# A two-layer convolution block on eight cores: the order around the first column maximum

## The chip, the cores and the metric

The kernel runs on the 8 cores of one Trainium2 chip. Each core computes one of the 8 images of the batch and nothing is exchanged between cores. A core has five engines that run their own instruction lists and wait for each other on semaphores: TensorE (PE in the profile, with its weight loads as PEld), VectorE (DVE), ScalarE (ACT), GpSimd (POOL), and SyncE (SP), which here only issues DMAs (SPq). The metric is the device time of the slowest core, in microseconds (us), as the median over runs.

## The reference

```python
def layer0(x):                                   # on the group-normalised x
    qkv = einsum('oc,bchw->bohw', qkv_w, x)      # 384 x 256 weights
    q = softmax(q, axis=head_dim) * scale
    k = softmax(k, axis=positions)               # over all 16384 positions
    context = einsum('bhdn,bhen->bhde', k, v / N)
    out = einsum('bhde,bhen->bhdn', context, q)
    y = einsum('oc,bchw->bohw', conv_w, out) + conv_b
    return instance_norm(y) * gamma + beta
x = x + layer0(_gn(x))                           # _gn: groups of 8 channels
x = x + layer1(_gn(x))                           # 1x1 convolution, weights adapted by pooled x
```

x is (8, 256, 128, 128) in float32. The softmax of k runs over all positions of an image, so its maximum per column (per channel of k) is taken chunk by chunk, as a running maximum.

## The kernel before

One core holds its whole image in SBUF (`x_sb`), as two halves of 128 channels and 32 chunks of 512 positions; one chunk has `NT` = 4 tiles of 128 positions. The program has four stages:

1. Load. SyncE issues the pieces of x (line 329), and VectorE takes the statistics of every chunk as it lands (L1096). The group mean and variance come from small products with the matrix `group`. The last chunks of half 1 are the "late" part: L1109 makes their share, L828 multiplies it into `ps_eq` (column 0 the mean, column 1 the mean of squares, in PSUM), and VectorE then makes three small values. `TT[:, 1:2]` is the mean (L1112), `TT[:, 0:1]` is minus its square and is the bias of ScalarE's logarithm (L1114 to L624), and `NM[:, 1:2]` is minus the mean with the centre taken out (L1115). `NM` is what x is shifted by, in L1117 for chunk 0 and in `low_half` and ScalarE's `high` for others.
2. Chunks. For each chunk TensorE makes q and k for all positions (`project_half` for chunks 0 and 1, whose half-0 products run during the load, `project` for the rest), each product in three parts of split precision (`PARTS`: high by high, high by low, low by high). Then comes the softmax of k: VectorE reduces the four tiles to a maximum per lane and column (`maximum_k`, L1128, into `ctxm`), TensorE transposes it (`transpose_max`, L847), VectorE reduces over lanes and updates the running maximum (`running_max`, L1140, L1144), TensorE turns that into a row (`row_of_max`, L851), ScalarE copies the row (L667), VectorE adds it to k (L1152), ScalarE exponentiates (`exp_k`, L636), and `product_S` (L872) multiplies the exponentials with the tokens of x (`xt`, loaded at L338). Beside it q is shifted, exponentiated (L647), summed (L1170, L1174), scaled on GpSimd (L462), split into high (L653, ScalarE) and low (L467, GpSimd), and multiplied with itself by `gram_matrix` (L880).
3. The attention output is mixed into x (L953).
4. The second layer (L1053) with its store.

All order is written out by hand: each engine executes its list as it stands in the file, and waits where a `wait_ge` says. The places that matter here lie between the end of the load and the first `gram_matrix`:

- SyncE waits for the last piece of x (L367), then issues the tokens of chunks 0 and 1 (L338), the value weights (L370, semaphore `wv_in`), and small weights.
- TensorE, after the products of half 1 for chunk 0 and two tiles of chunk 1, transposes chunk 0's maximum, does two more tiles, transposes the running maximum, waits for `spread_ready` and `wv_in`, and makes `ps_vbias` from the value weights (L893). `warm(5)` then issues ten multiplications of the identity whose results are overwritten (L784), and `product_S(0)` follows.

`low(3, 1)` and `low_q(0)` on GpSimd (L473, L467) stand between the scaled q of chunk 0 and `gram_matrix(0)`.

Of the kernel before, what the change touches and what calls it, by code (L numbers as in the profile page):

```python
# [7 lines left out]
ALU = mybir.AluOpType  # L8
# [5 lines left out]
HID = HEADS * DH  # L14
GC = 8
T = 512
NT = T // P
# [11 lines left out]
def block_program(nc, x, x_tok, qkv_t, conv_t, vecs_in, w1_t, se1_t, se_w, out):  # L29
# [42 lines left out]
    with ctx:  # L72
# [3 lines left out]
        def sem(name):  # L76
            return ctx.enter_context(nc.semaphore(name))
# [12 lines left out]
        wT = wide[:, 0:NH * 3 * HID].rearrange("p (h o) -> p h o", h=NH)  # L90
# [53 lines left out]
        late_eq, most_eq, centre, middle, side_shift, side_eq = DEV, D2, MR, SVAR, DELTA, RS  # L144
# [71 lines left out]
        def final(n, o, cols):  # L216
            return (PS[:, 3, :] if cols.start else ring[n % 2 * NH + o])[:, cols]
        ps_gmean, ps_gvar, ps_centre, ps_eq = PS[:, 4, 0:1], PS[:, 5, 0:1], PS[:, 7, 256:257], PS[:, 6, 0:2]
# [8 lines left out]
        wqk_in, wv_in = [sem(f"wqk_in{h}") for h in range(NH)], sem("wv_in")  # L227
# [5 lines left out]
        most_ready, centre_ps, centre_ready, most_eq_ready, side_ready, late_eq_ready, eq_ps, bias_ready = (  # L233
            sem(n) for n in ("most_ready", "centre_ps", "centre_ready", "most_eq_ready", "side_ready", "late_eq_ready", "eq_ps", "bias_ready"))
# [3 lines left out]
        nm_ready, spread_ready, vbias_ps, vbias_ready = (  # L238
            sem(n) for n in ("nm_ready", "spread_ready", "vbias_ps", "vbias_ready"))
# [86 lines left out]
        def _(sp):  # L326
# [7 lines left out]
            def load_tokens(g):  # L334
                u = g % 2
                if g >= 2:
                    sp.wait_ge(S_ps, g - 1)
                sp.dma_start(xt_v[:, u, :, 0:C], x_tok[g]).then_inc(xt_in[u], 16)  # L338
# [26 lines left out]
                sp.dma_start(dst[:, js.start - off:js.stop - off, :], se_w[h][:, js, :]).then_inc(se_in[h], 16)  # L365

            sp.wait_ge(x_in[-1], 16)  # L367
            for g in range(2):
                load_tokens(g)
            sp.dma_start(wT[:, :, 2 * HID:], qkv_t[:, :, 2 * HID:]).then_inc(wv_in, 16)  # L370
            sp.dma_start(convT[:, :], conv_t).then_inc(wc_in, 16)
            sp.dma_start(vecs[:, :, :], vecs_in).then_inc(vec_in, 16)
            sp.dma_start(w1T[:, :, :], w1_t).then_inc(w1_in, 16)
# [400 lines left out]
        def _(pe):  # L774
# [11 lines left out]
            def project_half(g, h, tiles=range(NT)):  # L786
                for m, (a, b) in enumerate(PARTS):
                    if h == 0 and m == 0:
                        pe.wait_ge(wh_ready, 1)
                        pe.wait_ge(wl_ready, 1)  # L790
                        pe.wait_ge(xl_ready, g + 1)
                    elif h == 1 and g == 0:
                        if a == 0:
                            pe.wait_ge(wh_ready, 2)
                            pe.wait_ge(xl_dve if b else xh_dve, 1)
                        else:
                            pe.wait_ge(wl_ready, 2)
                    elif h == 1 and m == 0:
                        pe.wait_ge(xl_dve, 2)
                    for t in tiles:  # L800
                        last = mm(ps_qk[g][:, t, :], xhl[:, g, b, h, t * P:(t + 1) * P], wqk[:, a, h, :],
                                  start=False, stop=(h == 1 and m == len(PARTS) - 1 and t % 2 == 1))
                if h == 1 and t == NT - 1:
                    last.then_inc(qk_ps, 1)
# [40 lines left out]
            def transpose_max(g):  # L845
                pe.wait_ge(kmax_ready, g + 1)
                transpose(ps_kmax, k_max, ident[:, :]).then_inc(kmax_ps, 1)  # L847

            def row_of_max(g):
                pe.wait_ge(negmax_ready, g + 1)  # L850
                transpose(ps_krow, shifts[:, (g + 1) % 3, 0:1].to_broadcast([P, P]), ident[:, :]).then_inc(krow_ps, 1)  # L851
# [31 lines left out]
                last.then_inc(gram_ps, 1)  # L883

            project_half(0, 1)
            project_half(1, 1, range(NT // 2))
            transpose_max(0)
            project_half(1, 1, range(NT // 2, NT))
            row_of_max(0)
            pe.wait_ge(spread_ready, 1)  # L890
            pe.wait_ge(wv_in, 16)
            for h in range(NH):
# [175 lines left out]
        def _(dve):  # L1068
            v_ = nc.vector
# [39 lines left out]
            v_.scalar_tensor_tensor(late_eq[:, 1:2], late_eq[:, 0:1], late_eq[:, 0:1], mv[:, 1, 1, 1:2],  # L1109
                                    ALU.mult, ALU.add).then_inc(late_eq_ready, 1)  # L1110
            dve.wait_ge(eq_ps, 1)
            v_.tensor_copy(TT[:, 1:2], ps_eq[:, 0:1])  # L1112
            dve.drain()
            v_.scalar_tensor_tensor(TT[:, 0:1], TT[:, 1:2], -1.0, TT[:, 1:2], ALU.mult, ALU.mult).then_inc(bias_ready, 1)  # L1114
            v_.scalar_tensor_tensor(NM[:, 1:2], TT[:, 1:2], -1.0, centre[:, 1:2], ALU.mult, ALU.subtract).then_inc(nm_ready, 1)  # L1115
            dve.drain()
            v_.tensor_scalar(xhl[:, 0, 0, 1, :], x_sb[:, 0, 1, :], NM[:, 1:2], None, ALU.add).then_inc(xh_dve, 1)  # L1117
            dve.drain()
# [229 lines left out]
```

## Time and profile before

| | |
|---|---|
| median of 3 runs | 385.78 us (385.64 to 385.85) |
| the profiled execution, its own time | 385.97 us |
| its span on the slowest core | 384.0 us |
| spans of the 8 cores | 382.2 to 384.0 us |
| PE busy | 334.4 us, 87% |
| DVE busy | 306.2 us, 80% |
| POOL busy | 250.9 us, 65% |
| ACT busy | 244.1 us, 64% |

Busy shares are averages over four stages with different limits. The page follows core 4, one of the two slowest. Its time lines name an instruction by engine and line; a group such as "L801 x12" is twelve instructions in a row, and the bracket behind a row is the idle time before it and what ended that.

### The profile page before, as it was taken

Reading aid. Unit: us, or ns where it says so; the run is one execution under the profiler, and the core shown is the slowest. Engines: PE = TensorE matmul, PEld = TensorE weight load, DVE = VectorE, ACT = ScalarE, POOL = GpSimd, SP = SyncE. Lnnn points to the kernel's source line nnn. Section 1 sums busy time; section 2 is a strip of 40 time slices with the busy share of each in tenths; the row PEclk is TensorE's granted clock in tenths of the full one; section 3 lists DMA queues with packets and bytes.
Section 4 is the critical chain, followed back from the end, with each engine's and each line's share of the span. In section 5 each row is a group of like instructions: output and inputs, shape, how many; then the busy total and the mean of one; then the engine's idle time right before and its main releaser. Section 6 shows DMA issues by size and latency. Waiting matters only on the chain.

```text
span 384.0 us, 5962 instructions; the slowest of 8 cores (382.2 to 384.0 us)
## 1 busy us (share of the span) xinstructions
PE 334.4 (87%) x2009; PEld 290.2 (76%) x2009; DVE 306.2 (80%) x552; ACT 244.1 (64%) x436; POOL 250.9 (65%) x227
## 2 busy tenths in 40 slices
PE   0003468999999999999999999999999999999996
PEld 0002167999999989998999978888887888888885
DVE  4678878998998889979898986788973777777775
ACT  1002745778888888888888835899983444444440
POOL 3000813789899998998899958999954454444541
PEclk9999869999999999999999999999999999999999
DMA  7999978546644555455654459686920455554546
GB/s 205 316 347 336 323 250 198 163 124 178 167 126 128 160 164 161 133 123 161 167 160 132 138 177 305 212 301 158 218 66 3 183 199 191 193 198 187 203 179 220
DMA packets 54190, 72.50 MB, mean 189 GB/s; under 512 B 6288, under 2 KB 38416, under 8 KB 52112
## 3 DMA queue, kind: packets, MB, share of 16 engines
q1 hardware_dynamic: 54160, 72.12, 61.4%
q8 instruction: 16, 0.26, 0.3%
q14 instruction: 14, 0.11, 0.1%
HBM read 47.47 MB, written 25.69 MB: 191 GB/s over the span
## 4 chain that ended last, share of the span: by engine, by line
PE 77%; SPq 11%; DMA 9%; DVE 1%; issue 1%; DVEq 0%; ACT 0%
PE PS L1053 23%; PE PS L839 19%; PE PS L872 13%; PE PS L953 12%; SPq L329 9%; DMA x_sb<-x 5%; PE PS L880 3%; DMA q_dram<-work 3%; DMA wide<-qkv_t 2%; PE PS L784 1%; PE PS L847 1%; PE PS L1030 1%; PE PS L851 1%; SPq L344 1%; SPq L338 1%
## 5 line engine op out<-in xcount | busy, mean ns | idle before, releaser
L839 PE MATMUL PS<-wqk,xhl 128*128 128x256 f32 x672 | 89.5, 285 | 0.0
L1053 PE MATMUL PS<-xhl,ws 128*128 128x512 f32 (+1 forms) x378 | 84.7, 386 | 0.0
L839 PEld LDWEIGHTS PS<-wqk,xhl 128*128 128x128 f32 x672 | 83.1, 188 | 0.0
L1053 PEld LDWEIGHTS PS<-xhl,ws 128*128 128x128 f32 x378 | 70.2, 188 | 14.3
L473 POOL TENSOR_TENSOR xhl<-work,xhl 128x512 fp32r<-128x512 f32 x58 | 74.7, 1289 | 6.5 <-ACT xhl L586 4.2
L565 POOL TENSOR_TENSOR xhl<-x_sb,xhl 128x512 fp32r<-128x512 f32 x32 | 41.8, 1308 | 49.8 <-ACT xhl L762 45.4
L762 ACT ACTIVATE xhl<-x_sb 128x512 fp32r<-128x512 f32 x62 | 39.1, 633 | 45.1 <-PE PS L1053 45.1
L872 PE MATMUL PS<-xt,work 128*128 128x258 f32 x256 | 64.9, 381 | 0.8 <-ACT work L636 0.8
L1304 DVE SCALAR_TENSOR_TENSOR x_sb<-PS,sm,x_sb 128x512 f32<-128x512 f32 (+1 forms) x65 | 46.0, 743 | 20.7 <-PE PS L1053 20.6
L586 ACT ACTIVATE xhl<-x_sb,sm 128x512 fp32r<-128x512 f32 x59 | 42.3, 716 | 11.5 <-PE PS L839 11.0
L872 PEld LDWEIGHTS PS<-xt,work 128*128 128x128 f32 x256 | 44.0, 191 | 7.1 <-ACT work L636 1.2
L1096 DVE BATCH_NORM_STATS2 bn<-x_sb 128x6 f32<-128x512 f32 x60 | 37.3, 682 | 12.1 <-DMA x_sb<-x 12.0
L462 POOL TENSOR_TENSOR work<-work,bn 128x512 f32<-128x512 f32 x32 | 33.6, 1051 | 20.3 <-DVE bn L1174 18.8
L591 ACT ACTIVATE work<-x_sb,sm 128x512 f32<-128x512 f32 x62 | 44.0, 710 | 0.2 <-POOL slot L473 0.2
L1260 DVE SCALAR_TENSOR_TENSOR x_sb<-PS,sm,x_sb 128x1024 f32<-128x1024 f32 (+2 forms) x23 | 38.2, 1697 | 5.3 <-PE PS L953 5.0
L467 POOL TENSOR_TENSOR qhl<-work,qhl 128x512 fp32r<-128x512 f32 x31 | 40.2, 1296 | 1.5 <-ACT qhl L653 1.5
L807 PE MATMUL PS<-mv,group 128*128 128x1 f32 x2 | 0.6, 348 | 34.3 <-DVE mv L1099 34.3
L1152 DVE TENSOR_TENSOR work<-PS,gram 128x512 f32<-128x512 f32 (+1 forms) x33 | 22.2, 675 | 6.1 <-ACT gram L667 5.7
L807 PEld LDWEIGHTS PS<-mv,group 128*128 128x128 f32 x2 | 0.5, 313 | 34.3 <-issue 34.3
L636 ACT ACTIVATE work<-work 128x512 f32<-128x512 f32 (+1 forms) x33 | 20.4, 621 | 8.1 <-DVE work L1152 8.1
L653 ACT ACTIVATE qhl<-work 128x512 fp32r<-128x512 f32 x31 | 19.2, 619 | 6.2 <-POOL work L462 6.1
L1128 DVE TENSOR_REDUCE ctxm<-PS 128x128 f32<-128x512 f32 x32 | 22.0, 688 | 0.7
(250 smaller groups left out, 570.7 us busy)
## 6 DMA issues: line engine op xcount, KB each, us to landing
xt<-x_tok SPq DMA_DIRECT2D x32, 512.0 KB, 4.7
x<-x_sb SPq DMA_DIRECT2D x31, 512.0 KB, 3.1
x_sb<-x SPq DMA_DIRECT2D x14, 1024.0 KB, 24.4
q_dram<-work SPq DMA_DIRECT2D x116, 64.0 KB, 3.4
work<-q_dram SPq DMA_DIRECT2D x8, 512.0 KB, 5.2
xt<-q_dram SPq DMA_DIRECT2D x6, 512.0 KB, 5.3
work<-se_w SPq DMA_DIRECT2D x4, 512.0 KB, 6.6
x_sb<-x SPq DMA_DIRECT2D x6, 256.0 KB, 23.8
```

The source lines that it names most:

```text
L467: gp.tensor_tensor(qhl_tok[:, g % 2, :, 1, :], q_tok[:, g % 2, :, :], qhl_tok[:, g % 2, :, 0, :].bitcast(F32), ALU.subtract).then_inc(ql_r ...
L473: gp.tensor_tensor(operand(g, 1, h), x_mid[:, MID[LOWS.index((g, h))], :], operand(g, 0, h).bitcast(F32), ALU.subtract).then_inc(xl_ready, 1)
L565: gp.tensor_tensor(xhl[:, b, 1, h, :], x_sb[:, n, h, :], xhl[:, b, 0, h, :].bitcast(F32), ALU.subtract).then_inc(x1l_pool, 1)
L586: sc.activation(tiles(g, operand(g, 0, h)), by_tile(g, x_sb[:, g, h, :]), ACT.Identity, bias=NM[:, h:h + 1]).then_inc(xh_ready, 1)
L591: sc.activation(tiles(g, x_mid[:, MID[LOWS.index((g, h))], :]), by_tile(g, x_sb[:, g, h, :]), ACT.Identity, bias=NM[:, h:h + 1])\
L762: sc.activation(xhl[:, n % 2, 0, h, :], x_sb[:, n, h, :], ACT.Copy).then_inc(x1h_ready, 1)
L839: last = mm(ps_qk[g % 2][:, t, :], operand(g, b, h)[:, t * P:(t + 1) * P], wqk[:, a, h, :], start=(n == 0), stop=(n == len(PARTS) * NH - 1))
L872: last = mm(ps_S[g], e_tok[:, g % 2, t, :], xt_v[:, g % 2, t, :], start=(t == 0), stop=(t == NT - 1))
L953: last = mm(mixed_banks(2 * n + c, 1, h)[:, 0, :], MThl[:, a, h * P:(h + 1) * P], q_pairs[n][:, c, b, :], start=(m == 0), stop=(m == len(P ...
L1053: last = mm(final(n, o, cols), WS[:, a, h, o * P:(o + 1) * P], parts[:, b, h, cols], start=(h == halves[0] and m == 0), stop=(h == halves[ ...
L1260: v_.scalar_tensor_tensor(x_sb[:, c:c + size, h, :], mixed_banks(c, size, h), A[:, h:h + 1], x_sb[:, c:c + size, h, :], ALU.mult, ALU.add) ...
L1304: v_.scalar_tensor_tensor(x_sb[:, n, o, cols], final(n, o, cols), DD[:, o:o + 1], x_sb[:, n, o, cols], ALU.add, ALU.add).then_inc(ring_use ...
```

## The change

Three edits, all between the end of the load and the first chunks:

```diff
             sp.wait_ge(x_in[-1], 16)
+            sp.dma_start(wT[:, :, 2 * HID:], qkv_t[:, :, 2 * HID:]).then_inc(wv_in, 16)
             for g in range(2):
                 load_tokens(g)
-            sp.dma_start(wT[:, :, 2 * HID:], qkv_t[:, :, 2 * HID:]).then_inc(wv_in, 16)
             sp.dma_start(convT[:, :], conv_t).then_inc(wc_in, 16)
...
             project_half(0, 1)
-            project_half(1, 1, range(NT // 2))
             transpose_max(0)
-            project_half(1, 1, range(NT // 2, NT))
+            project_half(1, 1, range(1))
             row_of_max(0)
+            project_half(1, 1, range(1, NT))
             pe.wait_ge(spread_ready, 1)
...
             dve.wait_ge(eq_ps, 1)
-            v_.tensor_copy(TT[:, 1:2], ps_eq[:, 0:1])
-            dve.drain()
-            v_.scalar_tensor_tensor(TT[:, 0:1], TT[:, 1:2], -1.0, TT[:, 1:2], ALU.mult, ALU.mult).then_inc(bias_ready, 1)
-            v_.scalar_tensor_tensor(NM[:, 1:2], TT[:, 1:2], -1.0, centre[:, 1:2], ALU.mult, ALU.subtract).then_inc(nm_ready, 1)
+            v_.scalar_tensor_tensor(NM[:, 1:2], ps_eq[:, 0:1], -1.0, centre[:, 1:2], ALU.mult, ALU.subtract).then_inc(nm_ready, 1)
+            v_.tensor_scalar(TT[:, 0:1], ps_eq[:, 0:1], ps_eq[:, 0:1], -1.0, ALU.mult, ALU.mult).then_inc(bias_ready, 1)
             dve.drain()
```

On TensorE, between the last warm-up of the load stage and the vbias products. `wqk,xhl` are the projection products, `ctxm` chunk 0's maximum, `shifts` the running maximum, `wide,bn` the products with the value weights:

```order
-L801 MATMUL PS<-wqk,xhl 128x256 x18
-L847 MATMUL PS<-ident,ctxm 128x128
-L801 MATMUL PS<-wqk,xhl 128x256 x6
-L851 MATMUL PS<-ident,shifts 128x128
+L801 MATMUL PS<-wqk,xhl 128x256 x12
+L847 MATMUL PS<-ident,ctxm 128x128
+L801 MATMUL PS<-wqk,xhl 128x256 x3
+L851 MATMUL PS<-ident,shifts 128x128
+L801 MATMUL PS<-wqk,xhl 128x256 x9
 L893 MATMUL PS<-wide,bn 128x128 x2
```

Six products of chunk 1 no longer stand ahead of the first transpose, and nine instead of none stand between the second transpose and the products with the value weights.

On SyncE's queue, behind the wait for the last piece of x. `wide<-qkv_t` is a load of projection weights, the one of shape 128x2x128 the value weights; `xt<-x_tok` are the tokens:

```order
 L332 DMA wide<-qkv_t 128x256
+L368 DMA wide<-qkv_t 128x2x128
 L338 DMA xt<-x_tok 128x4x256 x2
-L370 DMA wide<-qkv_t 128x2x128
 L371 DMA convT<-conv_t 128x256
```

One issue moves ahead of two. On VectorE one instruction of the three goes, with the drain behind it, and the other two change places. ScalarE's and GpSimd's lists are unchanged.

## Rows read from the trace of the kernel before

**Rows 1.** Spans and granted clock by core, us from first to last instruction.

```profile
core 1: 384.0 us, clock 0.986
core 4: 384.0 us, clock 0.987
```

**Rows 2.** Chain that ended last, core 4: start us, us, what.

```profile
57.94 6.82 DMA wide<-qkv_t
...
74.19 2.87 PE PS L839 x24
```

**Rows 3.** Time line of PE on core 4: start us, us, instructions, idle before.

```profile
60.34 1.71 PE L801 MATMUL PS<-wqk,xhl 128*128 128x256 f32 x12
...
63.10 0.27 PE L847 MATMUL PS<-ident,ctxm 128*128 128x128 f32 x1
...
63.99 0.32 PE L851 MATMUL PS<-ident,shifts 128*128 128x128 f32 x1
64.89 0.68 PE L893 MATMUL PS<-wide,bn 128*128 128x128 f32 x4 [0.58 <-DMA wide<-qkv_t]
...
66.53 1.04 PE L872 MATMUL PS<-xt,work 128*128 128x258 f32 x4
...
71.52 0.71 PE L880 MATMUL PS<-qhl 128*128 128x256 f32 x4
```

**Rows 4.** Time line of DVE on core 4, same columns.

```profile
58.81 0.16 DVE L1112 COPY sm<-PS 128x1 f32<-128x1 f32 x1 [0.48 <-PE PS L828]
59.05 0.16 DVE L1114 SCALAR_TENSOR_TENSOR sm<-sm 128x1 f32<-128x1 f32 x1
...
59.38 0.49 DVE L1117 TENSOR_SCALAR xhl<-x_sb,sm 128x512 fp32r<-128x512 f32 x1
...
62.16 0.68 DVE L1128 TENSOR_REDUCE ctxm<-PS 128x128 f32<-128x512 f32 x1
63.41 0.29 DVE L1140 TENSOR_REDUCE shifts<-PS 128x1 f32<-128x128 f32 x1 [0.58 <-PE PS L847]
```

**Rows 5.** Time lines of ACT and POOL on core 4, same columns.

```profile
59.25 0.26 ACT L624 ACTIVATE sm<-PS,sm 128x1 f32<-128x1 f32 x1 [4.87 <-DVE sm L1114]
65.39 0.63 ACT L636 ACTIVATE work<-work 128x512 f32<-128x512 f32 x1 [0.76 <-DVE work L1152]
...
70.07 1.30 POOL L467 TENSOR_TENSOR qhl<-work,qhl 128x512 fp32r<-128x512 f32 x1
```

**Rows 6.** Time line of PE on core 1, same columns.

```profile
60.56 1.72 PE L801 MATMUL PS<-wqk,xhl 128*128 128x256 f32 x12
...
65.82 0.68 PE L893 MATMUL PS<-wide,bn 128*128 128x128 f32 x4 [1.30 <-DMA wide<-qkv_t]
67.46 1.04 PE L872 MATMUL PS<-xt,work 128*128 128x258 f32 x4
...
72.30 0.64 PE L880 MATMUL PS<-qhl 128*128 128x256 f32 x4
```

**Rows 7.** Time line of PE on core 0, same columns.

```profile
62.66 0.32 PE L851 MATMUL PS<-ident,shifts 128*128 128x128 f32 x1
62.82 0.62 PE L893 MATMUL PS<-wide,bn 128*128 128x128 f32 x4
...
70.17 0.71 PE L880 MATMUL PS<-qhl 128*128 128x256 f32 x4 [0.32 <-POOL qhl L467]
```

**Rows 8.** First two token loads, core 4: issue ns, first and last start; issue to landing.

```profile
L338 SPq DMA_DIRECT2D xt<-x_tok x2: 618/649/680, 56.6 to 57.3; - x2
...
DMA to landing us min/median/max: 5.8/6.2/6.7
```

**Rows 9.** Stretches of core 4: us, busy by engine (instructions), PEclk, DMA share, GB/s.

```profile
51.00:53.00 2.00, 1.37 (x6) 1.40 (x7) 1.44 (x3) 2.00 (x3) 0.00 (x0) 0.50 1.03 248
53.00:56.00 3.00, 3.00 (x21) 3.00 (x19) 2.48 (x5) 1.38 (x2) 0.19 (x1) 0.70 0.70 248
```

**Rows 10.** The same view of core 1.

```profile
64.00:66.00 2.00, 0.70 (x5) 0.44 (x4) 1.87 (x4) 0.69 (x2) 1.07 (x4) 1.00 0.82 193
```

## The prediction

> **What bounds the kernel now.** I read the spans by core first [rows 1]: cores 1 and 4 end last, both at 384.0, and the execution's own time is 385.97, so 1.97 us lie outside the span. Its time is 0.19 above the median of the runs shown, 385.78. The clock is 0.986 and 0.987, so nothing is to be had there. Then the chain that ended last, core 4, at the place of the change [rows 2]: it runs over the load of the value weights, issued at 57.94 and landed 6.82 later, at 64.76, and from there on PE alone. From the first `gram_matrix` (L880) on PE has next to no gap in the chunk loop, where 24 projection products take 2.87 us. So what the change is worth is read from one number per core: the start of L880. Behind it the rest of the program took 384.0 - 71.52 = 312.5 us on core 4 [rows 1, 3] and 384.0 - 72.30 = 311.7 on core 1 [rows 1, 6]. I take this tail as unchanged, with that 0.8 as its spread.
>
> Which wait ends last ahead of L880 differs between cores. On core 1 PE stood 1.30 us for the value weights, did ten warm-ups, and ran from L872 at 67.46 to L880 at 72.30 without a wait: 4.84 us [rows 6]. On core 0 there was no wait for the weights, and L880 waited 0.32 for GpSimd's L467, the low part of q [rows 7]. Core 4 is between: 0.58 for the weights, then 71.52 - 66.53 = 4.99 from L872 to L880, so 0.15 over the bare 4.84, since L467 ended only at 70.07 + 1.30 = 71.37 [rows 3, 5]. So there are two chains: PE's own, which on some cores holds the DMA, and one over DVE, ACT and POOL that starts at chunk 0's maximum. The change works on both.
>
> **The late mean and bias.** Before, L1112 starts at 58.81, L1114 at 59.05, and L1117, the first user of `NM`, at 59.38 [rows 4]. Two small instructions that don't need each other and one drain fill 59.38 - 59.05 = 0.33. After, just that is left behind 58.81: L1117 (now L1115) starts at 59.14, 0.24 earlier. The drain between L1112's end (58.97) and L1114 is 0.08, so the second small instruction, now the bias, ends at 59.14 - 0.08 = 59.06 where the first of the pair ended at 59.21: 0.15 us by which L624 starts earlier than 59.25 [rows 4, 5]. A VectorE instruction that reads PSUM both as tensor and as per-lane scalar stands in no row. The nearest are the one-element copy from PSUM, 0.16, and the 128-column reduction from PSUM, 0.29 [rows 4]. It is one element, so I take 0.16; at 0.29 both gains fall by 0.13. All of this is on the path: the 0.24 reaches the maximum, the 0.15 reaches PE through the scaled weights.
>
> **Chunk 0's maximum.** VectorE starts L1128 at 62.16 before, now at 61.92. PE's twelve products of chunk 0 end at 60.34 + 1.71 = 62.05 before and 61.89 now, so they don't hold it [rows 3, 4]. It ends at 62.60. Before, the transpose L847 stood behind six products and started at 63.10, 0.26 after the maximum was there (62.84); now it starts at once, at 62.65. PE pays with idleness: its twelve products are issued by about 60.34 - 0.15 + 12 x 0.12 = 61.63 (0.12 is 2.87 / 24 [rows 2]), so it stands 1.02 us where it had work before. From L847 to L851 it was 63.99 - 63.10 = 0.89, through VectorE's two reductions, which start when L847 ends (L1140 at 63.41). L847 now finds PE empty and takes the 0.32 of L851 in place of 0.27, so this is 0.94, and L851 comes at 63.59 and not 63.99 [rows 3, 4]. Three products (0.36) fill part of it. So everything behind the row is 0.40 us earlier on ACT, DVE and POOL: exp_k (L636) at 64.99 to 65.62 and L467's end at 70.97 and not 71.37 [rows 5]. The maximum of chunk 1 needs the nine products that now come late: they are issued by 64.83 (below) and the last ends near 65.1. VectorE comes to it behind the shift of k, which ends as L636 starts (64.99), and the shift of q, which like L1128 has 512 columns and takes under 0.68 [rows 4, 5]: near 65.5. This cover is thin, 0.4 us; where it is gone the second chain loses what is over.
>
> **The nine products.** They now follow L851. The next product may start 0.16 behind it (62.66 to 62.82 on core 0 [rows 7]), at 63.75, and nine of 0.12 end at 64.83. Only then can L893 start, against 64.89 before on core 4 with the wait for the weights. From L893 to L872 it is 66.53 - 64.89 = 1.64 [rows 3], of which ten warm-ups are most; L872 is at 66.47. Its exponentials have been there since 65.62, 0.85 before. Then 4.84 to L880: 71.31, or 71.25 if L893 directly behind products saves the 0.06 of a cold start. POOL is ready at 70.97. So PE has become the bound, at 71.28, and the 0.40 on the other chain is given back down to 71.52 - 71.28 = 0.24.
>
> **The value weights.** Issued first, they start at 56.6 on core 4, where L338's first issue stood [rows 8]. No row shows a load that is first in the queue and this small. Above it is bounded by the first token load, 512 KB, 5.8 us to landing [rows 8]: 62.4. PE asks for them at 64.83. So the wait goes away on every core, whatever the exact value, and what is late next is PE's own list. On core 4 it hid nothing more, as worked out. On core 1 all is 60.56 - 60.34 = 0.22 later than on core 4, so L880 comes at 71.50 and not 72.30, 0.80 earlier; on core 0 the same working gives 0.2. What is behind in the queue pays: the two token loads start 0.7 us later. The second landed 6.7 after its issue at 57.3 [rows 8], so 64.0, now 64.7, or 65.4 if it also gives way to the 128 KB. L872 needs the first at 66.5, and chunk 1's at 71.7. Cover 1 us or more, price nothing. The later loads of small weights keep their place, and no issue behind them moves against PE.
>
> **A rule against this change.** PE's idle time grows from small pieces to one of 1.02 and one of about 0.2 to 0.4 within 2 us. On core 1 a stretch of 2 us with PE busy for only 0.70 kept the clock at 1.00 [rows 10]. The Trainium skill, TensorE: Matmul & The Clock Gate, section "HAM oscillation — how this bites in real kernels", says that idle gaps between bursts can put TensorE back to half its clock each time. By the trace the new gap is shorter than one that was survived; by the rule a longer gap would cost, and this one is a rival below.
>
> **The rivals.**
> 1. *Larger gain.* The slowest core is in most executions one like core 1, where the last piece of x lands late and the weights wait 1.3. The run shown has its tail at 311.7, the shortest of the two; with core 4's tail core 1 would have ended at 384.8. Then the gain is 0.6 to 0.8 of 385.78: 385.0. Against it: core 4, without such a wait, was as slow.
> 2. *Nothing.* The bias instruction takes 0.29 from PSUM, or chunk 1's late products hold the second chain, or a core without a wait for the weights ends last through a slow spill: the 0.24 shrinks to 0 to 0.1. 385.7 to 385.9.
> 3. *Slower: the clock falls in the gap of 1.02 ahead of L847.* When it fell during the load, it stayed at the lower level (0.50, 1.2 GHz) from before 51.00 until 1.8 us into the stretch from 53.00 (0.70 is 60% at 0.50) [rows 9], with work from 51.6 on: some 3.2 us of work at half clock, 1.6 us lost. With the 0.24 off: 385.78 + 1.6 - 0.24 = 387.1. It decides where the clock falls in that gap at all, on the slowest core alone. Against it stands [rows 10].
> 4. *Slower: the token load.* If `product_S(0)` came to wait for tokens, they would have to land over 2 us later than worked out. Price 0.5 to 1: 386.3 and more. Only heavy contention could do it.
>
> **How the numbers follow.** Core 4 would end at 384.0 - 0.24 = 383.76, core 1 at 383.2, or at 384.0 with core 4's tail against 384.8 before. With 1.97 outside and 0.19 for the median: 383.76 + 1.97 - 0.19 = 385.54. I say 385.5. Chances: the forecast (385.2 to 385.7) 0.50, rival 1 0.18, rival 2 0.22, rival 3 0.03, rival 4 and other disturbance 0.07. The measurement of this kernel tells about 0.2%, 0.77 us, from no change, so faster is below 385.01 and slower above 386.55. Most of rival 1 lies at that edge: faster 0.15, same 0.77, slower 0.08. The range reaches from rival 1 with the tail's spread, 384.7, to rival 2 with the spread of an execution, 386.2.
>
> **What would show it.** On PE after the change there is no wait for the value weights on any core; L847 some 0.45 earlier, behind an idle piece near 1 us ended by L1128; L851 0.4 earlier; L893 directly behind nine products; L872 without idle time; L880 without a wait for L467, 0.24 earlier than its old distance from the first L801 on cores without a wait, and 0.8 on one like core 1. On DVE L1115 0.24 earlier behind the small products. The granted clock stays 1.00 there. The prediction is wrong if L880 still waits for L467, if the clock falls, or if the tail behind L880 changes by more than 0.8 us.

## The result, and the profile after

| | kernel before | changed kernel |
|---|---|---|
| median | 385.85 us | 384.47 us |
| ratio, 95% interval | | 0.9967 [0.9955, 0.998] |
| measured again in another session | 385.87 us | 384.96 us |
| ratio there | | 0.9977 [0.9963, 0.9992] |
| profiled execution: time, span | 385.97, 384.0 us | 384.42, 382.5 us |

In this document every median, ratio and mean over cores is of fast executions only, since some executions are in a slower state, at 407 to 432 us.

The changed kernel is 0.9 to 1.4 us faster. The prediction said 385.5 us with a range from 384.7, so the first median, 384.47, fell below its range; the second, 384.96, lies inside it. The direction was right and the size, 0.28 below 385.78, was a factor of three to five too small. The second comparison, with more executions, puts the effect at 0.9 us or 0.23%.

The spans by core of the changed kernel, in the view of [rows 1]:

```profile
core 1: 380.9 us, clock 0.991
core 4: 381.5 us, clock 0.986
core 5: 382.5 us, clock 0.987
```

The slowest core is now 5. Its TensorE time line at the place of the change, which answers to [rows 3]:

```profile
57.95 0.38 PE L828 MATMUL PS<-sm,group_late 128*128 128x2 f32 x2 [0.33 <-DVE sm L1109]
58.20 1.58 PE L784 MATMUL PS<-ident 128*128 128x128 f32 x12
59.80 1.70 PE L801 MATMUL PS<-wqk,xhl 128*128 128x256 f32 x12
62.28 0.33 PE L847 MATMUL PS<-ident,ctxm 128*128 128x128 f32 x1 [0.79 <-DVE ctxm L1126]
62.37 0.60 PE L801 MATMUL PS<-wqk,xhl 128*128 128x256 f32 x3
63.22 0.32 PE L851 MATMUL PS<-ident,shifts 128*128 128x128 f32 x1 [0.26 <-DVE shifts L1142]
63.30 1.32 PE L801 MATMUL PS<-wqk,xhl 128*128 128x256 f32 x9
64.46 0.61 PE L893 MATMUL PS<-wide,bn 128*128 128x128 f32 x4
64.90 1.28 PE L784 MATMUL PS<-ident 128*128 128x128 f32 x10
66.02 1.04 PE L872 MATMUL PS<-xt,work 128*128 128x258 f32 x4
...
70.86 0.64 PE L880 MATMUL PS<-qhl 128*128 128x256 f32 x4
```

Read it from L828, the last small product of the load stage, since x lands at another moment on every core and in every execution. TensorE idles 0.79 us ahead of L847 and 0.26 ahead of L851, has no wait at L893, none at L872 and none at L880. L880 starts 70.86 - 57.95 = 12.91 us behind L828. Over all eight cores that distance is 12.80 to 12.91 us; in the kernel before it was 13.01 to 13.69, with core 4 at 71.52 - 58.39 = 13.13, from this row:

```profile
58.39 0.38 PE L828 MATMUL PS<-sm,group_late 128*128 128x2 f32 x2 [0.41 <-DVE sm L1109]
```

VectorE on the same core, which answers to [rows 4] (each line number behind the edit is two lower than before):

```profile
58.38 0.16 DVE L1112 SCALAR_TENSOR_TENSOR sm<-PS,sm 128x1 f32<-128x1 f32 x1 [0.47 <-PE PS L828]
58.45 0.22 DVE L1113 TENSOR_SCALAR sm<-PS 128x1 f32<-128x1 f32 x1
58.76 0.49 DVE L1115 TENSOR_SCALAR xhl<-x_sb,sm 128x512 fp32r<-128x512 f32 x1
...
61.54 0.69 DVE L1126 TENSOR_REDUCE ctxm<-PS 128x128 f32<-128x512 f32 x1
62.65 0.29 DVE L1138 TENSOR_REDUCE shifts<-PS 128x1 f32<-128x128 f32 x1 [0.42 <-PE PS L847]
```

The instruction that reads PSUM twice takes 0.22 us, between the 0.16 and 0.29 of its bounds. From L1112 to the first user of `NM` it is 0.38 us and was 0.57. On GpSimd (answers to [rows 5]) L467 ends at 69.29 + 1.31 = 70.60, 0.26 before L880 starts. Where L880 does wait for L467, in the kernel before, it starts 0.14 to 0.15 behind L467's end, so the GpSimd chain is only 0.11 us ahead of TensorE here:

```profile
69.29 1.31 POOL L467 TENSOR_TENSOR qhl<-work,qhl 128x512 fp32r<-128x512 f32 x1
```

The value weights on core 5, by the view of one tile (`wide`), answering to [rows 8]. They land 3.5 us after their issue at 56.1, so at 59.6, nearly 5 us before L893. Over the eight cores it is 2.5 to 4.0.

```profile
L368 SPq DMA_DIRECT2D wide<-qkv_t x1: 678/678/678, 56.1 to 56.1; - x1
...
DMA to landing us min/median/max: 3.5/3.5/3.5
```

TensorE's clock over its idle pieces (core 5, same columns as [rows 9]):

```profile
60.00:62.00 2.00, 1.49 (x12) 1.28 (x11) 2.00 (x7) 1.44 (x3) 0.69 (x2) 1.00 0.93 270
62.00:64.00 2.00, 1.46 (x11) 1.26 (x12) 1.37 (x5) 0.54 (x2) 1.52 (x3) 1.00 0.92 282
```

It stays at 1.00 (2.4 GHz). So far all is as worked out, and it accounts for 0.2 us on most cores. The rest lies in the part that the prediction took as unchanged. In the chunk loop, 80 us behind the change, stands this in the kernel before (VectorE's time line, core 4, chunk 15 counted from 0; the expectations below call it chunk 16):

```profile
142.34 0.29 DVE L1140 TENSOR_REDUCE shifts<-PS 128x1 f32<-128x128 f32 x1 [0.17 <-PE PS L847]
143.06 0.15 DVE L1144 TENSOR_REDUCE shifts<-shifts 128x1 f32<-128x2 f32 x1 [0.43 <-issue]
```

and this in the changed kernel, same core and chunk:

```profile
140.82 0.29 DVE L1138 TENSOR_REDUCE shifts<-PS 128x1 f32<-128x128 f32 x1 [0.17 <-PE PS L847]
141.18 0.15 DVE L1142 TENSOR_REDUCE shifts<-shifts 128x1 f32<-128x2 f32 x1
```

"issue" is idle time that no semaphore explains. The update of the running maximum came 0.72 us behind the reduction before and 0.36 now. It is on the path: L851 waits for it. The starts of L851 from chunk 13 to 16 in the kernel before, core 4,

```profile
132.38 0.27 PE L851 MATMUL PS<-ident,shifts 128*128 128x128 f32 x1
...
137.70 0.27 PE L851 MATMUL PS<-ident,shifts 128*128 128x128 f32 x1
...
143.27 0.32 PE L851 MATMUL PS<-ident,shifts 128*128 128x128 f32 x1
...
148.65 0.27 PE L851 MATMUL PS<-ident,shifts 128*128 128x128 f32 x1
```

are 5.32, 5.57 and 5.38 us apart. In the changed kernel all three distances are 5.32. The shortest over the cores is 5.32 for every pair of chunks around this one, in both kernels, so the 0.25 + 0.06 lie at this place and nowhere else in the loop. The idle piece is there on every core of the kernel before, with 0.42 or 0.43 us, always in this chunk, and on no core of the changed one. I measure the loop from the start of the fourth L851 to the start of the last, 28 chunks on. The shortest over the cores was 148.87 us before and is 148.55 now; the mean over the cores was 149.33 and is 148.77. The means hold waits for the spill of q too, which differ from core to core. The same instruction in the same chunk on eight cores is not contention. The change took two entries, a copy and a drain, out of VectorE's list.

Counting all records of VectorE in the trace of the kernel before (drains and waits included), the "issue" pieces longer than 0.4 us stand ahead of records 315, 443 and 571 on every core, counted from 0 and 128 apart. All three stand directly behind a drain in the program's order. The one at record 443 is as long as the others though the instruction ahead of that drain takes 0.65 us:

```profile
188.40 0.65 DVE L1170 TENSOR_REDUCE qsum<-work 128x16 f32<-128x512 f32 x1
189.47 0.25 DVE L1174 RECIPROCAL bn<-qsum 128x16 f32<-128x16 f32 x1 [0.42 <-issue]
```

In the changed kernel, whose list is two entries shorter ahead of them, other instructions stand at these positions. Record 443 is the accumulation, with a wait and no drain between it and the reciprocal of 0.25 us, and 0.20 us of idle time are left (core 4):

```profile
186.62 0.25 DVE L1172 RECIPROCAL bn<-qsum 128x16 f32<-128x16 f32 x1
187.07 0.49 DVE L1178 SCALAR_TENSOR_TENSOR spare<-spare,alpha,PS 128x258 f32<-128x258 f32 x1 [0.20 <-issue]
```

Record 315 there is the wait behind a shift of q of 0.68 us, and no idle time is seen.

The profile's DMA section has two queues of the kind "instruction", which no line of the program issues. In the 0.9 us around the idle piece it reads (core 4 of the kernel before, 142.3 to 143.2; packets, MB, share):

```profile
q14 instruction: 1, 0.01, 6.9%
```

and over the whole span `q14 instruction: 14, 0.11`, 8 KB each. This packet explains nothing by itself: around the idle pieces ahead of records 443 and 571 no such packet starts (on core 4 the nearest start 3.20 us before record 443, 0.70 behind it, and 3.12 behind record 571).

Against a pause every 128 entries stands the Trainium skill, Runtime: NRT & Kernel Launch, section "Instruction fetch mechanics": an engine's list is streamed in blocks of 16 KiB, 256 instructions, and crossing a block costs one step of a queue, "mostly hidden". The trace differs in the step (128 records of VectorE, and packets of 8 KB on q14; those on q8 are of 16 KB) and shows three crossings that are not hidden, at 0.42 to 0.44 us, one of them on the path. This gave a theory that experiments can hit or miss.

### The profile page after: what moved, and what is told of

It reads as the page before. It is cut to its first block, busy times and chain, and to the rows that moved or that the text cites. A ratio compares the mean times of both kernels' runs of the same rounds, so it can differ in the third digit from the quotient of the medians.

```text
span 382.5 us, 5960 instructions; the slowest of 8 cores (380.9 to 382.5 us)
## 1 busy us (share of the span) xinstructions
PE 333.9 (87%) x2009; PEld 290.4 (76%) x2009; DVE 306.2 (80%) x551; ACT 244.2 (64%) x436; POOL 250.5 (65%) x227
## 4 chain that ended last, share of the span: by engine, by line
PE 77%; DMA 11%; SPq 6%; DVE 3%; POOL 1%; issue 1%; DVEq 0%
PE PS L1053 23%; PE PS L839 20%; PE PS L872 13%; PE PS L953 12%; DMA x_sb<-x 8%; SPq L329 6%; PE PS L880 3%; DMA xhl<-q_dram 2%; DMA q_dram<-work 1%; PE PS L784 1%; PE PS L847 1%; PE PS L1030 1%; DVE bn L1096 1%; PE PS L851 1%; SPq L344 0%
## 5 line engine op out<-in xcount | busy, mean ns | idle before, releaser
L872 PE MATMUL PS<-xt,work 128*128 128x258 f32 x256 | 64.9, 381 | 0.8 <-ACT work L636 0.8
L872 PEld LDWEIGHTS PS<-xt,work 128*128 128x128 f32 x256 | 44.0, 191 | 7.0 <-ACT work L636 1.2
L467 POOL TENSOR_TENSOR qhl<-work,qhl 128x512 fp32r<-128x512 f32 x31 | 40.3, 1299 | 1.5 <-ACT qhl L653 1.5
```

The source lines that it names most:

```text
L467: gp.tensor_tensor(qhl_tok[:, g % 2, :, 1, :], q_tok[:, g % 2, :, :], qhl_tok[:, g % 2, :, 0, :].bitcast(F32), ALU.subtract).then_inc(ql_r ...
L872: last = mm(ps_S[g], e_tok[:, g % 2, t, :], xt_v[:, g % 2, t, :], start=(t == 0), stop=(t == NT - 1))
```

## The experiments

Three theories were on trial, and the clock. A: 0.2 us come at the first `gram_matrix`, as worked out; 0.3 from VectorE's pause every 128 records, which the two missing entries moved to a harmless place; and the late cores gain the wait for the value weights. B: the loop is shorter for another reason (DMA order, chance, TensorE's order). C: TensorE's order is what gains. The clock, last, might fall where TensorE idles.

All results in one table. "Cores" is the mean of the spans of all eight cores over the executions, less that of the kernel before in the same session (its standard error is 0.06 to 0.11); it feels each core's gain, the median of the time only the slowest's. "To L880" is the distance from L828, lowest and highest core; "loop" is the shortest loop over the cores.

| kernel | median | before | ratio, 95% | cores | to L880 | loop |
|---|---|---|---|---|---|---|
| before (first profile) | | | | 0 | 13.01 to 13.69 | 148.87 |
| changed, again | 384.96 | 385.87 | 0.9977 [0.9963, 0.9992] | -0.84 | 12.79 to 12.90 | 148.55 |
| weights first only | 385.73 | 385.66 | 0.9997 [0.9986, 1.0008] | -0.04 | 13.01 to 13.12 | 148.87 |
| TensorE's order only | 385.61 | 385.66 | 0.9991 [0.9977, 1.0005] | -0.10 | 12.96 to 13.45 | 148.87 |
| mean and bias only | 384.96 | 385.66 | 0.9979 [0.9965, 0.9993] | -0.51 | 12.84 to 13.22 | 148.55 |
| changed, 2 entries more | 385.77 | 385.66 | 0.9997 [0.9983, 1.001] | -0.23 | 12.79 to 12.90 | 148.87 |
| before, 2 entries fewer | 385.65 | 385.87 | 0.9989 [0.9975, 1.0002] | -0.26 | 13.01 to 13.11 | 148.55 |
| changed, old TensorE order | 385.11 | 385.87 | 0.9982 [0.9969, 0.9994] | -0.56 | 12.82 to 12.94 | 148.83 |
| changed, one warm-up | 384.99 | 385.87 | 0.9976 [0.9963, 0.9988] | -0.69 | 12.70 to 12.79 | 148.55 |
| one warm-up, low q first | 385.02 | 385.93 | 0.998 [0.9966, 0.9993] | -0.84 | 12.20 to 12.32 | 148.76 |
| one warm-up, low q first, old TensorE order | 385.02 | 385.93 | 0.9974 [0.9964, 0.9984] | -0.73 | 12.37 to 12.48 | 148.56 |
| changed, 4 entries more | 385.48 | 386.09 | 0.9978 [0.9964, 0.9992] | -0.67 | 12.80 to 12.90 | 148.55 |
| before, 2 entries more (one execution) | 385.41 | 385.93 | | -0.68 | 13.00 to 13.10 | 148.55 |

Two kernels without the pause in chunk 15 have a shortest loop above 148.55 (148.83 and 148.76). Their distance of L851 at chunk 15 is 5.32 us all the same; the rest stands in other chunks.

**Each edit alone.** The value weights first:

```diff
+            sp.dma_start(wT[:, :, 2 * HID:], qkv_t[:, :, 2 * HID:]).then_inc(wv_in, 16)
             for g in range(2):
                 load_tokens(g)
-            sp.dma_start(wT[:, :, 2 * HID:], qkv_t[:, :, 2 * HID:]).then_inc(wv_in, 16)
```

> The kernel before with the value weights issued ahead of the tokens, and nothing else. Theory A (the shift ahead of the first gram_matrix as worked out, plus a gap in VectorE's own instruction supply at L1144 that only the removed VectorE instructions move): PE has no wait for the value weights on any core, L880 still waits for L467 on all cores and starts 13.0 to 13.1 us behind L828 (13.01 to 13.69 before); the idle piece of 0.43 us ahead of L1144 in chunk 16 stays on all cores, and the shortest loop, from the fourth to the last row transpose L851, stays at 148.87 us. Time 0 to 0.6 below the kernel before, about 385.4. Theory B (the later stages are faster because the DMA order changed): the gap ahead of L1144 or the spill waits shrink here, and the time is 1 us below the kernel before.

No core waits for the weights, and the distance to L880 has lost its high end, 13.69, and kept its low one. The gap is still there. On core 1, whose twin had waited 1.30 us before, L893 follows L851 at once and the q chain is what is left over:

```profile
64.36 0.32 PE L851 MATMUL PS<-ident,shifts 128*128 128x128 f32 x1
64.52 0.62 PE L893 MATMUL PS<-wide,bn 128*128 128x128 f32 x4
66.44 1.14 PE L872 MATMUL PS<-xt,work 128*128 128x258 f32 x4 [0.18 <-ACT work L636]
...
71.87 0.71 PE L880 MATMUL PS<-qhl 128*128 128x256 f32 x4 [0.33 <-POOL qhl L467]
```

The time is not measurably different; theory A had named 385.4 and it is 385.73. TensorE's order alone:

```diff
-            project_half(1, 1, range(NT // 2))
             transpose_max(0)
-            project_half(1, 1, range(NT // 2, NT))
+            project_half(1, 1, range(1))
             row_of_max(0)
+            project_half(1, 1, range(1, NT))
```

> The kernel before with TensorE's order alone changed (transpose of chunk 0's maximum ahead of chunk 1's products). Theory A: PE idles about 0.8 us ahead of L847, L851 comes 0.15 earlier against L801, L893 then stands behind nine products or the value weights, and L880 starts 13.1 to 13.7 us behind L828, so no gain of its own; the gap ahead of L1144 in chunk 16 stays. Time within 0.3 of the kernel before. Theory B, that the TensorE order is what shortened the loop: the gap is gone here and the time is 0.5 to 1 us lower.

As theory A has it: TensorE idles 0.83 ahead of L847, the low end is 12.96 and not 13.01, the high end is still the wait for the weights, the gap stays. The time is not measurably different. The mean and bias alone:

```diff
-            v_.tensor_copy(TT[:, 1:2], ps_eq[:, 0:1])
-            dve.drain()
-            v_.scalar_tensor_tensor(TT[:, 0:1], TT[:, 1:2], -1.0, TT[:, 1:2], ALU.mult, ALU.mult).then_inc(bias_ready, 1)
...
+            v_.scalar_tensor_tensor(NM[:, 1:2], ps_eq[:, 0:1], -1.0, centre[:, 1:2], ALU.mult, ALU.subtract).then_inc(nm_ready, 1)
+            v_.tensor_scalar(TT[:, 0:1], ps_eq[:, 0:1], ps_eq[:, 0:1], -1.0, ALU.mult, ALU.mult).then_inc(bias_ready, 1)
```

> The kernel before with the late mean and bias made directly from PSUM, and nothing else (one VectorE instruction and one drain less). Theory A: L880 0.2 us earlier against L828 on cores that don't wait for the weights; the idle piece ahead of the update of the running maximum in chunk 16 is gone and stands ahead of the accumulation instead, so that the shortest loop is 148.55 and not 148.87 us; time about 0.5 below the kernel before, 385.3. Theory B (the loop is shorter by chance or by the DMA order): the loop stays at 148.87 at least and the time is at most 0.2 below the kernel before.

This edit alone gives 0.7 us in the median and 0.51 on the mean of the cores, the only one of the three that is clear of zero. Its gap is gone, the loop is 148.55, and the distance to L880 fell by 0.17 at the low end; 0.17 and 0.32 add up to 0.49. B said at most 0.2. Idle pieces of 0.23 and 0.20 us stand ahead of the accumulation, as expected, though in other chunks (records 188 and 443).

**Where the entries sit.** The changed kernel, with two entries of no effect at the head of VectorE's list:

```diff
             v_.memset(spots[:, :], 0.0)
+            dve.drain()
+            v_.memset(shifts[:, 0, 0:1], BIG)
```

> The changed kernel with one drain and one memset of a value that is already there added to VectorE's list at its very start, where VectorE waits for x anyway, so that its instructions sit at the same places of its list as in the kernel before. Theory A: the idle piece of 0.43 ahead of the update of the running maximum in chunk 16 comes back on all cores, the shortest loop is 148.87 us, and the time is 0.3 above the changed kernel, 384.8 where that has 384.5. Theory B (the loop's gain has nothing to do with where instructions sit): no gap there, 148.55 us, and the time of the changed kernel.

The gap is back, in the same chunk, on all eight cores (core 4 shown):

```profile
141.37 0.29 DVE L1140 TENSOR_REDUCE shifts<-PS 128x1 f32<-128x128 f32 x1 [0.17 <-PE PS L847]
142.09 0.16 DVE L1144 TENSOR_REDUCE shifts<-shifts 128x1 f32<-128x2 f32 x1 [0.42 <-issue]
```

The distance to L880 keeps its 12.79 to 12.90, so the gain at the head is intact and only the loop is longer, by the 0.32. The time came out higher than theory A had it: 385.77, no gain at all in the median where 0.3 of loss against the changed kernel was expected, though 0.23 of gain is left on the mean of the cores. In the same session the mean and bias alone, without the pause, have a mean 0.28 lower. In the profiled execution x was late on core 7 by over a microsecond; that is one of the executions and does not explain the median, which stays open. The opposite, the kernel before with two memsets given to GpSimd:

```diff
-            v_.memset(shifts[:, 0, 0:1], BIG)
-            v_.memset(spots[:, :], 0.0)
...
             step(gp.memset(eps[:, :], EPS))
+            step(gp.memset(shifts[:, 0, 0:1], BIG))
+            step(gp.memset(spots[:, :], 0.0))
```

> The kernel before, with two memsets moved from the head of VectorE's list to GpSimd's, where both engines wait for x: nothing of the change is in it, but each later VectorE instruction sits two places earlier, as in the changed kernel. Theory A: the idle piece of 0.43 ahead of L1144's twin in chunk 16 goes, the shortest loop is 148.55 us and not 148.87, L880 stays 13.0 to 13.7 behind L828, and the spans fall by 0.3 on the mean of the cores. Theory B (places don't matter, the new instructions do): the gap stays and nothing changes.

None of the change is in it, L880 stays at 13.01 to 13.11, and the gap is gone (core 4):

```profile
142.18 0.29 DVE L1140 TENSOR_REDUCE shifts<-PS 128x1 f32<-128x128 f32 x1 [0.17 <-PE PS L849]
142.54 0.15 DVE L1144 TENSOR_REDUCE shifts<-shifts 128x1 f32<-128x2 f32 x1
```

The loop is 148.55 and the mean of the cores 0.26 lower; the median is 0.22 lower, and by the interval of the ratio the time can't be told from no change. Then the kernel before with the two entries of the first padding:

> The kernel before with one drain and one memset more at the head of VectorE's list. If VectorE pauses ahead of its 188th, 316th and 444th record, whatever stands there (128 apart in the kernel before), the idle piece in chunk 16 now stands ahead of the reduction of the transposed maximum from PSUM, which stood two records earlier, and not ahead of the update behind it; the next one stands ahead of the stream transpose. That reduction waits 0.17 us for TensorE anyway, so the loop costs at most 0.43 - 0.17 = 0.26: 148.8 us for the shortest, between 148.55 and 148.87. If the gap belongs to the instruction, it stays ahead of the update, 148.87.

The gap is not at the update. It isn't at the reduction ahead of it either, which has its usual 0.17, and the loop is 148.55, below the 148.8 that I had allowed: the crossing costs nothing there (core 4):

```profile
139.86 0.68 DVE L1138 TENSOR_REDUCE qm<-PS 128x16 f32<-128x512 f32 x1
140.71 0.29 DVE L1142 TENSOR_REDUCE shifts<-PS 128x1 f32<-128x128 f32 x1 [0.17 <-PE PS L847]
```

In the kernel before a drain stood directly ahead of the crossing; now it is an instruction of 0.68 us, during which VectorE could pass the crossing. That reading fits the other crossings too: 0.42 to 0.44 of idle time directly behind a drain, even where 0.65 us of work stand ahead of the drain, 0.20 to 0.23 behind a reciprocal of 0.25 us, none behind 0.68. No run varies it by itself. Only one execution counts here, at 385.41, so it tells nothing of the time. Last, the changed kernel with four entries more:

```diff
             v_.memset(spots[:, :], 0.0)
+            dve.drain()
+            v_.memset(shifts[:, 0, 0:1], BIG)
+            dve.drain()
+            v_.memset(shifts[:, 0, 0:1], BIG)
```

> The changed kernel with two drains and two memsets more at the head of VectorE's list, twice what brought the idle piece back. If what counts is which record the pause of every 128th falls behind, this is the alignment of the kernel before with its one drain and memset more: no idle piece ahead of the update of the running maximum, the shortest loop 148.55 us, the stretch from the last L851 to L953 7.90 and not 8.03, L880 12.80 to 12.91 behind L828, and a mean over the cores 0 to 0.15 below the changed kernel's, median 384.9. If more records at the head cost time as such, the time is the 385.8 of the first padding or more.

Two entries more brought the gap back and four take it away again (core 4):

```profile
141.28 0.29 DVE L1142 TENSOR_REDUCE shifts<-PS 128x1 f32<-128x128 f32 x1 [0.17 <-PE PS L847]
141.65 0.15 DVE L1146 TENSOR_REDUCE shifts<-shifts 128x1 f32<-128x2 f32 x1
```

The loop is 148.55, the stretch from the last L851 to L953 is 7.89 at the lowest and not 8.02, as called (the pause ahead of record 571, behind the loop, would be the 0.13), and the ratio is that of the changed kernel. The median is 385.48 and not 384.9, but the kernel before was at 386.09 beside it: 0.6 lower, where the changed kernel had been 0.9 lower. The mean of the cores, -0.67 against -0.84 in the other session, missed what was expected by 0.2. So more entries at the head don't bring back the 385.8 of the first padding.

**The order, and what bounds the head.** The changed kernel again, and the changed kernel without its TensorE order (the second diff of this section taken back, the other two edits kept):

> The changed kernel once more, beside a copy of it whose later instructions sit elsewhere. Theory A (0.2 us at the first gram_matrix, 0.3 from the gap in VectorE's supply, and the wait for the value weights on late cores): the mean over the cores' spans lies 0.7 to 0.8 below that of the kernel before, the shortest loop is 148.55 us, and the median is 0.8 to 1.1 below, about 384.9. Theory B (the 1.4 us of the first comparison are the change's own): 1.4 us below, 384.4.

> The changed kernel without its change of TensorE's order. Theory A: L880 waits for L467 and starts 12.85 to 12.95 us behind L828 on every core, within 0.1 of the changed kernel (12.80 to 12.91), so the order is worth nothing and the time is the changed kernel's. Theory C (the order is what gains): L880 at 13.0 or more, time 0.2 to 0.3 above the changed kernel.

For the changed kernel theory A held: the median is 384.96 and the cores' mean 0.84 lower, where 384.9 and 0.7 to 0.8 were expected, and B's 384.4 did not come again.

L880 comes at 12.82 to 12.94 with the old order, against 12.79 to 12.90: the order is worth 0.03 us, and L880 waits for L467 again (0.34 on core 3). The time is 0.15 higher in the median and 0.28 in the cores' mean, which is the size that C had named, but the head doesn't explain it; the loops of that profile have long waits for the spill of q, up to 150.26 us, which differ from execution to execution. C has no support at the place where it would act, and what made the difference in the mean stays open. Then four of five warm-ups away:

```diff
-            warm(5, ps_S[0])
+            warm(1, ps_S[0])
```

> The changed kernel with one warm-up call in place of five ahead of product_S(0), two passes and not ten. Theory A (TensorE's own list bounds L880 by 0.2 to 0.3 over L467): L893 to L872 shrinks from 1.56 to 0.7, L880 comes 0.15 to 0.25 earlier and then waits for L467; the granted clock stays 1.00; time 0.2 below the changed kernel. Rival: the clock falls behind the gap ahead of L847 once less work follows, and the time is 1 us or more above.

The clock stays at 1.00. L893 to L872 shrinks from 1.56 to 0.84, so TensorE comes to L872 0.7 us sooner; it then idles 0.33 to 0.35 ahead of L880 for L467. L880 comes at 12.70 to 12.79: 0.1 gained, less than the 0.15 to 0.25 expected, and nothing in the time. The 0.1 is the 0.26 between L467's end and L880 in the changed kernel less the 0.15 that L880 needs behind L467 where it waits. So I also moved GpSimd's low part of q for chunk 0 ahead of chunk 3's low half:

```diff
                 scale_q(g)
+                if g == 0:
+                    low_q(0)
                 if g + 3 < NCH:
                     low(g + 3, 1)
-                low_q(g)
+                if g > 0:
+                    low_q(g)
```

> The changed kernel with one warm-up call in place of five ahead of product_S(0), and with GpSimd's low part of q of chunk 0 made ahead of chunk 3's low half. By the two chains as read so far, L467 starts 0.55 us earlier (when ScalarE's high part is there) and TensorE reaches L880 0.9 us earlier, so L880 starts 12.1 to 12.3 us behind L828 and not 12.80 to 12.91, and product_S(1) then waits up to 0.2 for its exponentials: 0.6 us below the changed kernel, about 384.3. Rival: the chain over the row of maxima of chunk 1 binds directly behind, product_S(1) takes the gain back, and the time is the changed kernel's, 385.0.

The same with the old TensorE order:

> The same with TensorE's order as before the change (chunk 1's products around the first transpose). Theory: with the q chain shortened the order matters: the row comes 0.17 later, so everything behind it on ScalarE and VectorE does, and L880 and product_S(1) start 0.1 to 0.3 us later than with the new order; 384.5. Rival (order worth nothing in either setting): the same time and places within 0.05.

With the new order L880 comes at 12.20 to 12.32, the 0.6 us earlier that was expected. The rival still took most of it: from L880 to the fourth L851 it is now 8.03 to 8.06 us and was 7.65, since the maximum of chunk 2 is not there when its transpose (here L850) is reached. Core 0, time line of PE and then the view of waits between 68 and 74:

```profile
70.04 1.03 PE L875 MATMUL PS<-xt,work 128*128 128x258 f32 x4
71.14 0.33 PE L850 MATMUL PS<-ident,ctxm 128*128 128x128 f32 x1
```

```profile
PEld PS L850 <- DVE ctxm L1129: 0.5, 1, 0.5
```

0.2 us would be left, and the median (385.02) and the cores' mean show none of it. In this setting the new order is worth 0.16 at L880 (12.20 to 12.32 against 12.37 to 12.48), and nothing measurable in the time. No version is measurably faster than the changed kernel.

## Why the prediction was wrong

- **Late mean and bias.** Right in mechanism. L1115 came 0.19 us earlier behind L1112 and not 0.24, the bias instruction took 0.22 and not 0.16, inside its bounds.
- **Chunk 0's maximum.** Right but for one term. From L828 to L847 it was 63.10 - 58.39 = 4.71 and is 4.33; to L851 5.60 and 5.27, so 0.33 and not 0.40 earlier. TensorE idles 0.79, not 1.02: the profile's idle time starts at the modelled end of the last product, while I counted from its issue. The term that was left out is the hand-over from GpSimd: the prediction set L467's end, 70.97, against TensorE's 71.28, but its own rows have L880 0.15 behind L467's end (71.37 and 71.52). So the slack was 0.16 and not 0.31, and it measured 0.11.
- **The nine products.** Right. L893 behind L828: 6.50 and 6.51. L872 8.14 and 8.07. L880 waits for nothing and is 13.13 - 12.91 = 0.22 earlier, where 0.24 was predicted. L467 ends 0.26 us before; that TensorE has become the bound, by 0.1, is what the run with one warm-up shows.
- **The value weights.** Right that the wait goes everywhere and that the tokens don't hurt. The landing took 2.5 to 4.0 us, under the bound of 5.8. As an edit alone it changed neither the median (385.73 against 385.66) nor the cores' mean (-0.04) measurably.
- **The tail.** This is the step that failed: "I take this tail as unchanged, with that 0.8 as its spread." It was not unchanged. The loop became 0.32 us shorter on each core, 80 us behind the place of the edits, because a pause of VectorE at a fixed position of its list stood on the path before and does not now. The whole tail went from 312.5 to 311.8 on core 4 and by 0.78 on the mean of the cores: just inside the 0.8 that the prediction had set as the sign of being wrong, which was too wide to catch this. The pause was in the trace, in VectorE's waits as "issue", and on all eight cores; the prediction looked for effects only where the edits act by their semaphores. With it, the forecast would have been 0.24 + 0.32 below 385.78, 385.2, which is 0.3 above the 384.96 of the second session.
- **The rivals.** "Larger gain" named a size near what came, 0.6 to 0.8, but for another reason: the late cores' wait. That part exists: the way to L880 on core 1 became 0.79 shorter (13.69 to 12.90). It is not what carries the result, as the first single-edit run shows, so that its 385.0 is near the 384.96 is luck. Clock and tokens did not come. "Nothing" did not either.
- **The sum.** On the mean of the cores: 0.33 at L880 (13.18 to 12.85 in the two first profiles, with what the late cores gained) and 0.32 in the loop are 0.65 of the 0.84 measured again. Another 0.05 lies from L880 to the fourth L851, 7.65 us on every core now and 7.70 on the mean before. The 0.14 that is left is of the size by which such means differ between kernels that should be alike (0.15 to 0.3 above), and stays open. So does the larger 1.4 us of the first comparison, of which the second session confirmed 0.9.

## What to carry to other kernels

An edit that adds or removes an instruction acts twice: at its place, and on where every later instruction of that engine falls in its supply. Look in the kernel before for idle pieces marked "issue" that repeat on all cores, count the records to them, and ask where a shift by the edit's few entries puts them; two entries of no effect alone shortened the loop here by 0.32 us or lengthened it again, and a comparison of two variants may be decided by them. To test an edit's own worth, pad it back to the old count. And with eight cores of which the slowest counts, compare distances between two instructions over all cores, and not only the time.

## What the runs showed that I had not expected

- VectorE pauses 0.42 to 0.44 us ahead of every 128th record of its list where a drain stands directly ahead: at records 315, 443 and 571 in the kernel before. Shifting the list by two moved it off the path (148.55 us of loop), by two back brought it on again (148.87). What the pause is made of is not shown. That VectorE's list is supplied in pieces of 128 entries is read from the count alone; the 8 KB packet in the same microsecond as the piece at record 315 has no twin at records 443 and 571.
- Without a drain, 0.20 to 0.23 us of it are seen behind a reciprocal of 0.25 us, and nothing behind an instruction of 0.68 us.
- A two-sided read of PSUM on VectorE (tensor and per-lane scalar) of one element took 0.22 us.
- A 128 KB load that is first in the queue landed 2.5 to 4.0 us after its issue over the eight cores; behind two loads of 512 KB it had taken 4.6 to 7.5.
- TensorE stood idle for 0.79 and 0.26 us within 2 us at a granted clock of 1.00, with only two passes of warm-up behind it as with ten.
